# Five weight buffers, reversed chunk order and a second DMA queue in a spherical convolution

## The edit

The chunk order is reversed (chunk 0 now holds order 0, of which only the real weights are wanted). Weights have five buffers in place of three: a new region, and the space that held block 0 of `x` from the start of the middle stage. Chunk 0's weights are loaded during the first samples. The loads of `x` (4 DMAs of 1 MB) and of the inverse table (in the new region, no longer a tensor of its own) stand behind the weights of chunk 13. The last pair's stores of spectra, the loads of spectra, the stores of products and sample 0's loads of products are issued by ScalarE. Three of sample 0's inverse slices run between product 13 and product 14. The diff, cut to its core:

```diff
+SLOT_OF = [j % 5 for j in range(CHUNKS - 2)] + [1, 3]
 def chunk_orders(j):
-    m = CHUNKS - 1 - j
-    return [(m, 0, MODES - m), (CHUNKS + j, MODES - m, CHUNKS - j)]
+    return [(j, 0, MODES - j), (MODES - 1 - j, MODES - j, j + 1)]
...
-        region_u = sb("region_u", WEIGHTS + PIX)
+        region_e = sb("region_e", WEIGHTS)
+        region_u = sb("region_u", 2 * WEIGHTS)
...
-              for region, at in ((region_x, 0), (region_x, WEIGHTS), (region_u, 0))]
+              for region, at in ((region_e, 0), (region_x, 0), (region_u, 0), (region_x, WEIGHTS), (region_u, WEIGHTS))]
...
-        inv_p = sb("inv_p", CHUNKS * 4 * LAT).ap().rearrange("p (j k) -> p j k", j=CHUNKS)
+        inv_p = region_e[:, 0:CHUNKS * 4 * LAT].rearrange("p (j k) -> p j k", j=CHUNKS)
...
 @block.sync, after load_sample(3):
+            first = wt[0]
+            sp.dma_start(first[:, 0:MODES, 0, :], w_spec[0, :, 0:MODES, 0, :]).then_inc(s_wl[0], 16)
+            sp.dma_start(first[:, MODES, :, :], w_spec[0, :, MODES, :, :]).then_inc(s_wl[0], 16)
 @block.sync, middle stage:
             sp.wait_ge(s_tr, (B - 1) * BATCHES)
-            load_weights(0, 0, None)
+            load_weights(1)
             sp.wait_ge(s_dft, (B - 1) * WAVES)
-            load_weights(2, 2, None)
+            load_weights(2)
             sp.wait_ge(s_tr, B * BATCHES)
-            load_weights(1, 1, None)
-            for half in range(2):
-                store_spectra(PAIRS - 1, half)
-            sp.wait_ge(s_xo, 128 * PAIRS + 128)
-            for j in range(2):
-                load_spectra(j, j, True)
+            load_weights(3)
+            sp.wait_ge(s_dft, B * WAVES)
+            load_weights(4)
+            for j in range(9):
+                load_weights(j + 5, j)           # waits for product j
+            sp.wait_ge(s_mix, 10)
             for k in range(LOADS):
                 sp.dma_start(xb[:, k * LOAD:(k + 1) * LOAD], xv[0, :, k * LOAD:(k + 1) * LOAD]).then_inc(s_xb[k], 16)
-            ...                                  # per chunk: load_spectra, load_weights, store_chunk
+            sp.wait_ge(s_mix, 11)
+            sp.dma_start(inv_p[0:ROWS_PAD, :, :], inv_legendre).then_inc(s_ip, 16)
+            load_weights(14, 11)
+            load_weights(15, 13)
 @block.scalar, middle stage:
+            for k in range(4):
+                store_quarter(k)                 # 4 DMAs each
+            act.wait_ge(s_xo, 128 * PAIRS)
+            for k in range(4):
+                act.wait_ge(s_xq[k], 64)
+            for j in range(2):
+                load_spectra(j)
+            for j in range(CHUNKS):
+                if j + 2 < CHUNKS:
+                    load_spectra(j + 2)
+                copy_product(j)
+                if j == CHUNKS - 3:
+                    act.wait_ge(s_pad, 1)
+                    act.wait_ge(s_yo[0], 64 * (CHUNKS - 4) // 2)
+                    load_products(0, CHUNKS - 4, s_yt0)
+                store_chunk(j)
+            for e in range(2):
+                act.wait_ge(s_yo[e], 64 * CHUNKS // 2)
+            load_products(CHUNKS - 4, CHUNKS, s_yt)
 @block.tensor, middle stage:
+            centre(0)
+            for j in range(CHUNKS - 2):
+                centre(j + 1)
+                product(j)
+            centre(CHUNKS - 1)
+            pe.wait_ge(s_ip, 16)
+            pe.wait_ge(s_xs, CHUNKS)
+            for i in range(3):
+                inverse_slice(0, i, True)
+            product(CHUNKS - 2)
+            product(CHUNKS - 1)
+            inverse_slice(0, 3, True)
```

More of the change, by code:

```diff
@@ L41, in chunk_orders, with turn_of @@
 def chunk_orders(j):
-    m = CHUNKS - 1 - j
-    return [(m, 0, MODES - m), (CHUNKS + j, MODES - m, CHUNKS - j)]
+    return [(j, 0, MODES - j), (MODES - 1 - j, MODES - j, j + 1)]
+def turn_of(j):
+    return sum(SLOT_OF[n] == SLOT_OF[j] for n in range(j + 1))
 def build(nc, x, w_spec, dft, legendre, inv_legendre, inv_dft, ident, group_avg, center, one_sht,
@@ L61, in build @@
         region_l = sb("region_l", 2 * 9 * C)
-        region_s = sb("region_s", 2 * TERMS * (2 * B + 24))
+        region_s = sb("region_s", CHUNKS * 4 * TERMS)
         u = [region_u[:, h * WEIGHTS:h * WEIGHTS + PIX].rearrange("p (c h) -> p c h", c=C) for h in range(2)]
@@ L77, in build @@
             at += 2 * B * TERMS
+        at = CHUNKS * C
         for s in range(2):
-            xs.append(region_s[:, at:at + TERMS * 24].rearrange("p (t k) -> p t k", k=24))
+            xs.append(region_d[:, at:at + TERMS * 24].rearrange("p (t k) -> p t k", k=24))
             at += TERMS * 24
-        assert at <= 2 * TERMS * (2 * B + 24)
+        assert at <= COMP * C // 2
         ys = [region_l[:, s * 9 * C:(s + 1) * 9 * C] for s in range(2)]
@@ L177, in build @@
         s_xo = sem("s_xo")
-        s_wl = [sem(f"s_wl{s}") for s in range(3)]
+        s_xq = [sem(f"s_xq{k}") for k in range(4)]
+        s_wl = [sem(f"s_wl{s}") for s in range(5)]
         s_xm = [sem(f"s_xm{s}") for s in range(2)]
@@ L277, in _, with load_weights @@
                 load_sample(2 * p + 3, 1, False)
-            def load_weights(j, s, mixed):
+            def load_weights(j, mixed=None):
                 if mixed is not None:
[L282 to L297, removed]
+                    sp.wait_ge(s_mix, mixed + 1)
+                sp.dma_start(wt[SLOT_OF[j]], w_spec[j, :, :, :, :]).then_inc(s_wl[SLOT_OF[j]], 16)
             def load_products(b, j0, j1, done):
@@ L302, in load_products @@
                                  spec_y[b + B * r, j0:j1, :, :].rearrange("j t o -> t j o")).then_inc(done, 16)
-            sp.dma_start(inv_p[0:ROWS_PAD, :, :], inv_legendre).then_inc(s_ip, 16)
             for half in range(2):
@@ L363, in sample @@
                                      xv[b + 1, :, k * LOAD:(k + 1) * LOAD]).then_inc(s_xb[k], 16)
+            for e in range(2):
+                sp.wait_ge(s_yo[e], 64 * CHUNKS // 2)
             sp.wait_ge(s_il, 4)
@@ L521, in _, with product @@
                 .then_inc(s_f1c, 1)
-            def product(j, e, slot, loaded, first, real=0):
-                pe.wait_ge(s_wl[slot], 16 * loaded)
+            def product(j):
+                e, slot, real = j % 2, SLOT_OF[j], MODES if j == 0 else 0
+                pe.wait_ge(s_wl[slot], 16 * turn_of(j) + (16 if slot == 0 else 0))
                 pe.wait_ge(s_xs, j + 1)
-                if not first:
+                if j >= 2:
                     pe.wait_ge(s_ya, j - 1)
@@ L541, in product, with centre @@
                 ins.then_inc(s_mix, 1)
-            def centre(j, e, loaded):
-                pe.wait_ge(s_xm[e], 16 * loaded)
-                if not (isinstance(j, int) and j == 0):
+            def centre(j):
+                pe.wait_ge(s_xm[j % 2], 16 * (j // 2 + 1))
+                if j:
                     pe.wait_ge(s_xs, j)
                 for k in range(2):
-                    ins = nc.tensor.matmul(banks(6 + k, 1)[:, 0:B * TERMS], c_center[:, :], xm[e][:, k, :],
+                    ins = nc.tensor.matmul(banks(6 + k, 1)[:, 0:B * TERMS], c_center[:, :], xm[j % 2][:, k, :],
                                            start=True, stop=True)
                 ins.then_inc(s_cx, 1)
[L553 to L566, removed]
             def inverse_slice(b, i, first):
[L570 to L573, removed]
                 half = SLICES // 2
+                at = 0 if first and i >= half and i % 2 == 0 else 6
+                back = 1
                 if i == 0 and not first:
@@ L580, in inverse_slice @@
                     pe.wait_ge(s_zd, half * b + half)
-                elif i >= half + back:
-                    pe.wait_ge(s_ztd, half * b + i - half - back + 1)
+                elif i >= half + (2 if first else 1):
+                    pe.wait_ge(s_ztd, half * b + i - half - (1 if first else 0))
                 if i < half:
@@ L667, in sample @@
                         turn(n - 1, i - 1, first, last)
-            for i in range(SLICES):
+            pe.wait_ge(s_f1, 1)
+            centre(0)
[10 more added lines that the diff above has]
+            inverse_slice(0, 3, True)
+            pe.wait_ge(s_ya, CHUNKS - 1)
+            pe.wait_ge(s_yd, CHUNKS - 1)
+            for i in range(4, SLICES):
                 inverse_slice(0, i, True)
@@ L738, in _, with store_quarter @@
             over_samples(act, forward, lambda: act.wait_ge(s_const, CONST))
-            def copy_product(jj, s, first):
-                j = jj * 2 + s
+            def store_quarter(k):
+                j, p = slice(k * CHUNKS // 4, (k + 1) * CHUNKS // 4), PAIRS - 1
+                for done in (s_la, s_dl):
+                    act.wait_ge(done, POLES // 2 * B + k + 1)
+                for r in range(2):
+                    for e in range(2):
+                        act.dma_start(spec_x[j, e:C:2, r, bass.ts(p, 2), :].rearrange("j c s t -> c j (s t)"),
+                                      x_spec[64 * r:64 * r + 64, j, e, :, :].rearrange("p j s t -> p j (s t)"))\
```

(77 more changed lines are left out.)

## The computation

```python
def block(x):                                    # x: 8 x 128 channels x 64 latitudes x 128 longitudes, f32
    y  = ln_ch(x)                                # over channels
    xf = einsum('bckm,mlk->bclm', rfft(y) * 2*pi/128, PCT_FWD)          # forward transform
    yf = einsum('bihw,oihw->bohw', xf[:, :, :32, :32], w_r + 1j * w_i)  # a weight matrix per mode
    y  = irfft(einsum('bclm,mlk->bckm', pad(yf), PCT))                  # inverse transform
    y  = gelu(y + conv1x1(x, skip_w, skip_b))
    z  = conv1x1(gelu(conv1x1(ln_ch(y), fc1)), fc2)
    return gelu(y + z)
out = x + block(group_norm(x))                   # 32 groups of 4 channels
```

## The kernel as it stood

| what | value |
|---|---|
| time, median of 3 | 1075.45 us (1074.86 to 1078.21) |
| profiled execution, its own time | 1076.03 us |
| its span | 1074.2 us |
| mean granted TensorE clock | 0.944 |
| PE, DVE, ACT, POOL busy in the span | 87%, 54%, 47%, 31% |
| DMA mean over the span | 176 GB/s |
| one chunk's weights, one DMA, issue to landing (median) | 4224 KB, 15.7 us |
| one chunk's spectra, issue to landing (median) | 264 KB, 11.9 us |

### One profiled run, no edit

One profiled execution on the slowest core, in us unless ns is written; L12 is line 12 of the kernel. 1 busy time (PEld: TensorE's weight loads), 2 busy tenths in 40 slices (PEclk: granted clock), 3 DMA queues, 4 the chain that ended last, 5 costly groups with the idle time before them and its releaser, 6 DMA issues.

```text
span 1074.2 us, 18506 instructions
## 1 busy us (share of the span) xinstructions
PE 933.6 (87%) x6742; PEld 684.5 (64%) x6742; DVE 579.5 (54%) x1158; ACT 505.0 (47%) x1098; POOL 330.2 (31%) x198
## 2 busy tenths in 40 slices
PE   1599999999656555677999999999999999999994
PEld 1499999999645444455666666666666666665652
DVE  5888887762134232255555555555555555555443
ACT  1798998888212121120343444434434434344543
POOL 2312333330000000000343443544434435444454
PEclk9599999999978687789999999999999999999998
DMA  9443649469496999981132423333324233323312
GB/s 369 170 153 125 191 150 160 140 60 397 145 408 243 404 403 385 398 237 26 40 138 98 158 98 137 118 137 118 137 98 157 98 137 118 137 98 137 142 74 98
DMA packets 63898, 188.89 MB, mean 176 GB/s; under 512 B 21271, under 2 KB 43287, under 8 KB 53527
## 3 DMA queue, kind: packets, MB, share of 16 engines
q1 hardware_dynamic: 63862, 188.42, 50.2%
HBM read 146.20 MB, written 42.21 MB: 175 GB/s over the span
## 4 chain that ended last, share of the span: by engine, by line
issue 38%; PE 18%; POOL 15%; ACT 11%; DMA 10%; DVE 5%; SPq 2%; POOLq 0%; ACTq 0%; DVEq 0%
POOL region_x L410 13%; DMA region_s<-spec_x 8%; ACT region_u L695 6%; PE ps L481 5%; ACT region_d L703 4%; PE ps L537 4%; PE ps L443 2%; PE ps L464 2%; DVE gn_st L832 2%; PE ps L549 2%; POOL l_r L402 1%; SPq L295 1%; DVE region_l L956 1%; DVE ln_st L866 1%; PE ps L590 1%
## 5 line engine op out<-in xcount | busy, mean ns | idle before, releaser
L402 POOL TENSOR_TENSOR l_r<-l_w,minus_half 128x8 f32<-128x8 f32 x64 | 105.4, 1647 | 571.0 <-DVE l_w L1000 570.8
L985 DVE TENSOR_TENSOR region_x<-ps,region_x 128x1024 f32<-128x1024 f32 x64 | 78.4, 1224 | 193.2 <-PE ps L652 193.2
L695 ACT ACTIVATE region_u<-ps,ln_r 128x128 f32<-128x128 f32 x512 | 167.8, 495 | 11.2 <-DVE ln_r L880 11.1
L769 ACT ACTIVATE region_x<-l_r 128x512 f32<-128x512 f32 x64 | 40.2, 629 | 265.6 <-POOL l_r L402 265.6
L410 POOL TENSOR_TENSOR region_x<-region_x,region_u 128x1024 f32<-128x1024 f32 x64 | 150.9, 2358 | 7.9 <-ACT region_x L783 7.9
L615 PEld LDWEIGHTS ps<-c_idft,region_u 128*128 128x128 f32 x512 | 97.3, 190 | 67.8 <-issue 61.2
L612 PE MATMUL ps<-region_u,skip_s 128*128 128x512 f32 x256 | 131.0, 593 | 1.4 <-DVE region_u L979 1.4
L615 PE MATMUL ps<-c_idft,region_u 128*128 128x256 f32 x512 | 131.4, 379 | 0.0
L464 PE MATMUL ps<-c_dft,region_u 128*128 128x128 f32 x1024 | 125.7, 279 | 1.4 <-ACT region_u L695 0.9
L388 POOL TENSOR_SCALAR region_x<-region_x,gn_ab 128x1024 f32<-128x1024 f32 x64 | 75.5, 1196 | 161.6 <-DVE gn_ab L859 161.6
L652 PE MATMUL ps<-region_x,c_fc 128*128 128x512 f32 x256 | 121.1, 595 | 4.4 <-ACT region_x L789 4.4
(11 more groups left out here) (65 smaller groups left out, 1211.5 us busy)
## 6 DMA issues: line engine op xcount, KB each, us to landing
region_x<-in_w_spec SPq DMA_DIRECT2D x14, 4224.0 KB, 15.7
region_x<-in_x SPq DMA_DIRECT2D x32, 1024.0 KB, 4.8
region_u<-in_x SPq DMA_DIRECT2D x32, 1024.0 KB, 5.4
out_dram<-region_x SPq DMA_DIRECT2D x64, 512.0 KB, 2.9
spec_x<-region_s SPq DMA_DIRECT2D x32, 132.0 KB, 4.3
region_u<-in_w_spec SPq DMA_DIRECT2D x1, 4224.0 KB, 13.4
region_s<-spec_x SPq DMA_DIRECT2D x16, 264.0 KB, 11.9
region_d<-spec_y SPq DMA_DIRECT2D x14, 264.0 KB
```

What stands on the lines that cost most here:

```text
L402: nc.gpsimd.tensor_tensor(l2_r[i % 2][:, :], l2_w[i % 2][:, :], minus_half[:, :], ALU.pow)\
L695: ins = nc.scalar.activation(u[h][:, :, k * BATCH + t], banks(2 * (k % REGIONS), 2)[:, t * 128:(t + 1) * 128], ACT.Copy, scale=ln_r[k % RE ...
```

## Measured

New time over old: 1.0686, so slower.

| | before | after |
|---|---|---|
| time, median | 1076.83 us (4 runs) | 1151.51 us (4 runs) |
| ratio, 95% interval | | 1.0686 (1.0665 to 1.0707) |
| profiled execution, its own time | 1076.03 us | 1153.05 us |
| its span | 1074.2 us | 1151.3 us |
| mean granted TensorE clock | 0.944 | 0.902 |

The change costs 75 us, and the engines do the same work in longer time. Where it went is read from four moments on TensorE, taken from the timelines (start of an entry plus its length, us of the span).

What follows compares the result with a forecast made beforehand. Two limits were taken, DMA bandwidth and the chain of spectra loads, at 12.2 to 12.5 us a chunk. DMA gave 13 us off, the chain only 6; 10 was taken, so 1065 us, range 1051 to 1084 us.

Steps and rivals of the forecast that it cites:

- Two chunks cost 12.5 us plus one load of spectra: Middle stage, five buffers in stock: TensorE's chain needs 12.5 us plus one load of spectra per two chunks.
- A load of spectra of 8 us on ScalarE's own queue: Middle stage: a load on ScalarE's queue takes 8 us, giving 10.3 us a chunk and chunk 13 near 440 us.
- The strongest way to the other side: Middle stage: small transfers wait no less than 12.56 us, chunk 13 ends near 460 us, time 1090 us; slower: chance 0.27.
- What can be won is DMA time that stood empty: DMA time at 320 to 340 us, 8.7 us short of 400 GB/s, and some 2 us in its neighbours can be won.
- DMA bandwidth alone was the limit: Middle stage: DMA engines full from 343 to 465 us, 12.2 us a chunk at 400 GB/s; 13 us off if so.
- About 31 us from product 13 to the last product: Behind chunk 13: three slices, a product load and two products of 5.97 us take about 31 us, ending at 471 us.

## Looking back

### Why the prediction was wrong

The prediction took 10 us off (1065 us, 1051 to 1084); the kernel went from 1076.83 to 1151.51 us. The main cause: loads of spectra and stores of products, moved to ScalarE's queue, land only when the 4224 KB weight transfers on SyncE's queue are through, because the two queues pass one packet each by turns and a packet of weights is a row of 33 KB. A load of spectra went from 12.56 us to 21.3 us. With these small transfers alone given back to SyncE, the changed kernel took 1101.61 us, 50 us less; with them alone put on ScalarE's queue, the kernel before took 1128.00 us, 50 us more.

- **Two chunks cost 12.5 us plus one load of spectra.** Right to some 1.5 us. With 21.3 us for the load it gives 33.8 us, and the chain of waits showed 34.0 us; in the kernels with a part put back or altered most steps came out up to 1.5 us below such a sum.
- **A load of spectra of 8 us on ScalarE's own queue.** This is the step that failed. It was a guess, since no row of the kernel before had two queues at work; the rows showed only 12.56 us in one queue. The measured 21.3 us made the pace of two chunks 34.0 us in place of the 20.5 us forecast, and product 13 ended at 508.7 us in place of 440 us. Cutting each weight transfer into eleven pieces, with nothing else changed, shortened its rows from 33 to 3 KB, brought the loads of spectra in the chain of waits, from 316 us on and but for one, to 9.3 to 9.9 us and the kernel to 1099.60 us. So the wait is set by what passes on the other queue at each turn, and not by the bytes in flight. In the changed kernel 191 packets of SyncE's queue passed beside 192 of ScalarE's in 14 us, with weights in pieces 1196 beside 1194 in 10 us. The Trainium skill, in "DMA: Bandwidth & Descriptors", section "Queues, rings and completion order", states that a DMA engine takes turns between the queue rows that have work and changes over only when a whole packet is drained; the trace agrees, with one packet of the one queue for one of the other in both kernels.
- **The strongest way to the other side: small transfers wait behind whole weight transfers, 1090 us.** The mechanism was named, and its price was too low. It took one load's 12.56 us of before as what such a wait costs. But two products end 5 us apart, so the load has two weight transfers to let pass (one was issued 4.5 us ahead of it, the other 0.65 us behind it), and four stores stand ahead of it in its own queue.
- **What can be won is DMA time that stood empty, some 10.7 us.** The place was right and the gain did not come. With the small transfers, the last stores of spectra and the slices all put back, the gap at 320 to 340 us was filled (400 GB/s for 226), and the kernel took 1094.25 us. Five buffers moved weights earlier, but the loads of spectra still set 23.6 us for two chunks, and the DMA engines stood idle later, for the last two chunks' weights wait for products 11 and 13. Two spare buffers had gone to x and to the inverse table. That DMA bandwidth alone was the limit is not borne out: while the weights in stock lasted, the kernel with weights in eleven pieces took 20.7 us for two chunks, under the 24.4 us that their bytes need at 400 GB/s, because its loads of spectra were shorter.
- **About 31 us from product 13 to the last product, 471 us against 474.6 us before.** 41.4 us were measured, and in the kernel before the last product ended at 476.8 us; 474.6 us was the end of the last but one. The slices were taken at 1.98 us each from a stretch at full clock; here they ran at 3.77 us, with the granted clock at 0.50 after TensorE had stood still. The wait for the last load of spectra, 14.27 us, was left out. Moving the slices back behind the last product alone gave only some 6 us (1145.19 us), as they then stood in a row behind it.
- **The start was left out.** Product 0 ended 9.7 us later, and sixteen stores of spectra, which ScalarE took 14.37 us to issue, stand in the chain ahead of it. With the small transfers alone back on SyncE it ended at 311.6 us; with eight stores by SyncE too, and the fifth weight transfer behind the first loads of spectra, at 304.8 us, as before. These last two were not tried apart.

Left open: with the small transfers on SyncE's queue the kernel stays 23.6 us behind the kernel before. Putting back the last stores of spectra and the slices took 7 us of these (1094.25 us), both in one run; the other 17 us lie in the traces from product 13 on (22.3 us to the end of product 15 and 28.7 us from there to the first sum, against 15.4 and 19.0), and no run changed the order of x and the inverse table.

### What to carry to other kernels

Ahead of giving small transfers a queue of their own, look at what the other queue holds at that time: if it is megabytes in long rows, each packet of a small load may have to wait for one such row, and the load takes longer than in one ordered queue. Cutting the large transfers so that their rows get short is the remedy to try. Deeper buffers help only where the chain waits for what they hold; here it waited for spectra, and with the small transfers in one queue five buffers took no less from product 0 to 13 (157.3 us) than three (156.9 us). Three buffers with weights in pieces were not tried. A row's duration at full clock should not price work that is put behind a long wait of TensorE.

### What the runs showed of the hardware

- A 264 KB load that shared the DMA engines with 4224 KB transfers took 11 to 15 us in the same queue (kernel before, from 318 us on), 19.6 to 21.8 us in another (kernel after, 318 to 473 us), and 9.3 to 9.9 us in another when the large ones were cut into 384 KB.
- Two queues with work passed one packet each by turns, 191 to 192 and 1196 to 1194, whether a packet of the one was a row of 33 KB or of 3 KB.
- The issue of a store of spectra took 0.64 us for 66 KB as for 132 KB, so the same bytes took 6.24 us to issue in eight stores and 14.37 us in sixteen.
- The granted clock was 0.50 (1.2 GHz) after TensorE had stood still, and the same slice took 3.77 us in place of 1.98 us.
- The 1536 KB inverse table, 96 rows of 16 KB, took 9.0 us from issue to landing in the kernel after, while the DMA engines showed shares of 0.73 and 0.94 at only 184 and 214 GB/s (480 to 488 us); weights moved at 430 to 445 GB/s.
